# Attention of all 25 node tiles moved ahead of the FFN steps, with edge batches placed among it

**Profile.** The page is one execution under the profiler, slowest core; times in us unless marked ns, Lnnn a source line. Parts: engine busy times, 40 slices in busy tenths (PEclk is TensorE's granted clock), DMA queues, the critical chain, the costliest instruction groups (busy, mean ns, idle before and its releaser), DMA issues.

```text
span 2056.3 us, 26234 instructions
## 1 busy us (share of the span) xinstructions
PE 1638.3 (80%) x8793; PEld 1308.7 (64%) x8793; DVE 1416.8 (69%) x3269; ACT 919.0 (45%) x2454; POOL 1239.3 (60%) x984
## 2 busy tenths in 40 slices
PE   2988769999676799887767999876679989337998
PEld 1434358888433698874436898743468978227997
DVE  6776767766677678666776776577766655779613
ACT  0115326656443366564433665443345645014443
POOL 0417737788887378888773788887637884551100
PEclk9999879999888799998878999988789999668999
DMA  6675425555764256568452555675496594110002
GB/s 127 189 221 146 129 72 143 156 155 159 192 165 119 68 154 167 158 162 206 123 137 73 151 156 159 165 191 134 114 174 160 160 213 116 49 27 1 1 1 63
DMA packets 216029, 270.33 MB, mean 131 GB/s; under 512 B 119704, under 2 KB 164832, under 8 KB 215895
## 3 DMA queue, kind: packets, MB, share of 16 engines
q0 software_dynamic: 148128, 164.73, 32.2%
q1 hardware_dynamic: 67767, 103.93, 18.2%
HBM read 193.74 MB, written 73.90 MB: 130 GB/s over the span
## 4 chain that ended last, share of the span: by engine, by line
PE 35%; POOL 25%; DVE 22%; issue 9%; DMA 4%; ACT 3%; SPq 2%; DVEq 0%; ACTq 0%; POOLq 0%
POOL QWB L485 13%; POOL KV L492 12%; PE bank L1273 8%; PE bank L1282 8%; PE bank L1320 4%; PE bank L1299 4%; DMA KV<-kv_tab,src_i 3%; PE bank L1361 3%; DVE S L756 3%; PE bank L1338 3%; DVE QWB L712 2%; DVE L L718 2%; PE bank L1315 2%; DVE S L743 2%; PE bank L1257 2%
## 5 line engine op out<-in xcount | busy, mean ns | idle before, releaser
L485 POOL DMA_INDIRECT QWB<-q_tab,dst_i x400 | 529.0, 1323 | 238.9 <-DVE L L718 123.3
L492 POOL DMA_INDIRECT KV<-kv_tab,src_i x400 | 530.5, 1326 | 155.9 <-issue 116.7
L1282 PE MATMUL bank<-w_down,hg 128*125 128x256 f32 x2000 | 468.2, 389 | 0.0
L1273 PE MATMUL bank<-hT,w_big 128*128 128x125 f32 x4000 | 468.1, 275 | 0.0
L1273 PEld LDWEIGHTS bank<-hT,w_big 128*128 128x128 f32 x4000 | 457.9, 192 | 0.3
L1282 PEld LDWEIGHTS bank<-w_down,hg 128*125 128x125 f32 x2000 | 377.3, 193 | 54.7
L1117 ACT ACTIVATE hg<-bank,b_mix 128x125 f32<-128x125 f32 x800 | 226.8, 382 | 44.0 <-PE bank L1273 43.3
L1320 PE MATMUL bank<-w_qkv,hT 128*125 128x512 f32 x400 | 227.5, 699 | 0.0
L1315 PE MATMUL bank<-w_qkv,hT 128*125 128x256 f32 x400 | 126.0, 443 | 126.9 <-ACT hT L1107 92.2
L1133 ACT ACTIVATE L<-M 125x8 f32<-125x8 f32 x80 | 17.6, 219 | 395.4 <-DVE E L727 395.4
L712 DVE TENSOR_TENSOR QWB<-QWB,KV 125x1280 f32<-125x1280 f32 x80 | 118.9, 1486 | 92.7 <-DMA KV<-kv_tab,src_i 91.3
(11 more groups left out here) (215 smaller groups left out, 2217.2 us busy)
## 6 DMA issues: line engine op xcount, KB each, us to landing
log<-S SPq DMA_DIRECT2D x80, 595.0 KB
QWB<-q_tab,dst_i POOLq DMA_INDIRECT x400, 4.4
KV<-kv_tab,src_i POOLq DMA_INDIRECT x400, 5.5
log<-S SPq DMA_DIRECT2D x80, 69.1 KB
w_big<-in_L_mix_W SPq DMA_DIRECT2D x4, 1024.0 KB, 11.8
w_down<-in_L_mix_W SPq DMA_DIRECT2D x4, 1024.0 KB, 21.0
kv_tab<-kvs SPq DMA_DIRECT2D x5, 577.5 KB
xm<-in_x SPq DMA_DIRECT2D x5, 560.0 KB
```

Of the source, the lines that this page charges most:

```text
L485: gp.indirect_dma_start(out=Q[:, b % 2, t, :], out_offset=None, in_=q_tab, in_offset=bass.IndirectOffsetOnAxis(ap=dst_i[:, b * T + t:b * T ...
L492: gp.indirect_dma_start(out=KV[:, b % 2, t, :], out_offset=None, in_=kv_tab, in_offset=bass.IndirectOffsetOnAxis(ap=src_i[:, b * T + t:b * ...
L1273: ins = mm(psH(i, half)[:, k, :], w_big[:, c, (4 * half + k) * 128:(4 * half + k + 1) * 128], columns_in[:, c, :], start=(c == 0), stop=(c ...
L1282: ins = mm(psY(i), hg[:, i % 2, k, :], w_down[:, k, :], start=False, stop=(k == KC - 1))
```

**Timings so far.**

- time, median of 3 runs: 2044.65 us (2042.32 to 2062.05)
- the profiled execution's own time: 2058.09 us
- its span: 2056.3 us
- busy: PE, DVE, ACT, POOL: 1638.3 (80%), 1416.8 (69%), 919.0 (45%), 1239.3 us (60%)
- chain that ended last: PE 35%, POOL 25%, DVE 22%, issue 9%, DMA 4%
- L485 POOL gathers of queries, x400: 529.0 us, mean 1323 ns
- L492 POOL gathers of keys and values, x400: 530.5 us, mean 1326 ns
- L712, L718 DVE, logits half, x80 each: mean 1486 and 1481 ns
- L743, L756 DVE, sums half, x80 and x320: mean 1538 and 503 ns
- L1361 PE attention matmul, x400: 120.9 us, mean 431 ns

**Reference program.**

```python
def _gnn_layer(x, edge_index, ...):
    logits = jnp.einsum('ehd,ehd->eh', q[dst], k[src]) / jnp.sqrt(jnp.float32(D))
    seg_max = jax.ops.segment_max(logits, dst, num_segments=n)
    expv = jnp.exp(logits - seg_max[dst])
    denom = jax.ops.segment_sum(expv, dst, num_segments=n)
    attn = expv / denom[dst]
    agg = jax.ops.segment_sum(attn[:, :, None] * v[src], dst, num_segments=n)
...
def _forward(x, Wq, Wk, Wv, Wo, bo, ln1_g, ln1_b, W1, b1, W2, b2, ln2_g, ln2_b):
    for i in range(DEPTH):                      # DEPTH = 4
        h = _layernorm(x, ln1_g[i], ln1_b[i])
        x = x + _linear_attn(h, Wq[i], Wk[i], Wv[i], Wo[i], bo[i])
        h = _layernorm(x, ln2_g[i], ln2_b[i])
        x = x + (jax.nn.gelu(h @ W1[i] + b1[i], approximate=False) @ W2[i] + b2[i])
    return x
...
x = x + gnn(xn) + mix(xn)
x = x + ffn(layernorm(x))
```

**Modification.** AHEAD goes from 10 to 25 (NT), so "c" holds the attention of every tile and "f" holds none. Six edge halves per layer (after tiles 3, 7, 11, 15, 19 and 23) are in "c" instead of two, and each FFN step has one half, where tiles 4, 12 and 20 had two. The first layer works off 39 halves instead of 38, the next two 43 instead of 42 each, and the last layer what is left: 35 instead of 38, in which 8 FFN steps instead of 4 have no half. The order of transposes and the PSUM banks follow AHEAD: odd transposes of queries use bank 5, and attention products go round banks 6, 7 and 1 for all tiles.

```diff
-AHEAD = 10
+AHEAD = NT
@@ edge_table
         for i in range(AHEAD):
-            take(("c", L, i), int(i in (4, 9)))
+            take(("c", L, i), int(i % 4 == 3))
         for i in range(NT):
-            take(("f", L, i), 1 + int(i in (4, 12, 20)))
+            take(("f", L, i), 1)
@@ transposes
-        for i in range(AHEAD + 1):
+        for i in range(NT):
             add("q", L, i)
@@ scalar
                 for i in range(AHEAD):
-                    turned(("q", L, i + 1))
+                    if i + 1 < NT:
+                        turned(("q", L, i + 1))
                     edge_weights(EDGES["c", L, i])
@@ tensor
                 for i in range(AHEAD):
-                    turn_queries(i + 1)
+                    if i + 1 < NT:
+                        turn_queries(i + 1)
                     attention(i)
```

**Outcome.** Change in run time: +4.7%.

The changed kernel takes 2146.42 us (median of 4 runs, 2139.59 to 2158.38) against 2050.85 us before: a ratio of 1.0469, 95% interval 1.0388 to 1.0549. The profiled execution has a span of 2137.8 us, 81.5 us above that of before.

The account below looks back on a forecast made before the run. PE and POOL's gathers were taken as close limits in the FFN stage, the PE-ACT-DVE chain in attention. Per layer plus 50, minus 17, minus 5 or so: plus 28, plus 112 over four layers; 2155 us, range 2105 to 2195.

Parts of the forecast that it names:

- +50 us for the attention stage: Attention (c) stage, per layer: all 25 tiles and six edge halves there, 68 to 78 us instead of 23.
- -17 us for the FFN stage: FFN (f) stage, per layer: falls from about 212 us to 192 to 198 us.
- -5 us for the projections: Next a stage, per layer: 5 us or so shorter, because it starts with POOL less behind.
- 68 to 78 us: Attention stage: expected length instead of 23 us, with PE at most three tiles ahead and its products doubled by the low clock.
- DVE's program order: Attention stage: DVE stops the PE, ACT, DVE chain of tiles for edges and statistics, with nothing hidden behind FFN matmuls.
- 63 us of DVE's work: Attention stage: 25 tiles (20 us), five statistics groups (18 us), three logits and three sums halves (25 us).
- 192 to 198 us: FFN stage: expected length after the change; POOL at one half per step keeps it from falling further.
- The term for its gain: FFN stage: 15 steps without attention, 1.03 us plus about 0.2 us transpose each, some 16 us; stalls add a few us.
- about 212 us: FFN stage: its length before the change, as the prediction took it.
- a few us of stalls: FFN stage: what the three doubled edge halves add to the gain from moving attention out.

Follow-up runs that it names:

- even counts: The changed kernel without the edge half in step 0 of each FFN stage (38, 42 and 42 halves in the first three layers): 2088.62 us, ratio 1.0154.

**Why the prediction was right.**

The forecast was 2155 us, in a range of 2105 to 2195 us, from +50 us for the attention stage, -17 us for the FFN stage and -5 us for the projections of each layer. The measured time is 2146.4 us against 2050.9 us. The direction and part of the reason were right; that the number came so close was luck, because errors of opposite sign met in it.

**The main cause** of the 96 us has two parts, and the larger was not in the forecast. First, attention that cost little between the FFN's matmuls got a stage of its own, in which TensorE, ScalarE and VectorE wait for one another. Second, the number of background halves became odd, so that two FFN stages and two attention stages ended with a logits half (the half of an edge batch that multiplies queries and keys; the sums half weights the values). ScalarE has to take the weights from those logits before it may hand TensorE the next rows. Over four layers the attention stages grew from 93.5 to 286.5 us, by 193 us, and the FFN stages with the idle stretch behind them shrank by only 97 us, while no engine but PE was busy for longer, and PE by 16.5 us. The parts, taken one after the other:

- With six edge halves instead of two in the attention stage and 24 instead of 28 in the FFN stage, and the attention left woven in, the kernel took 2063.5 us against 2050.8 us, 13 us more. In layers 0 to 2 this part even pays: +17.3 us in the attention stage, -22.9 us in the FFN stage. Layer 3's attention stage is 21 us longer than the others, with a wait of 30.2 us for a store of edge sums that was issued behind bulk reloads.
- With the attention of the other 15 tiles moved as well, and still 24 halves in the FFN stage, the kernel took 2088.6 us, 25 us more. In layers 0 to 2 a tile cost 1.7 us in the attention stage and gave back 0.8 us in the FFN stage.
- With 25 halves in the FFN stage, which is the whole change and makes the counts odd, it took 2146.4 us, 58 us more. TensorE then idles 19.5 and 17.3 us behind the two FFN stages that end with a logits half, and 2.1 us behind the one that ends with a sums half, and the attention stages that end with a logits half take 73.6 and 79.9 us instead of 66.1 us. That the order is the cause and not the number was tested: with one half less in the projections, and still 25 in every FFN stage, all three FFN stages ended with a sums half, the stretch was 2.6 to 4.2 us, and the kernel took 2114.6 us. The 25th half itself costs some 3 us per layer.

Moved without the halves, the attention cost more: 2123.2 us against 2050.8 us. Per layer the attention stage rose from 23.4 to 48.6 us, 1.68 us for each of 15 tiles, and the FFN stage fell from 226.8 to 218.1 us, 0.58 us per tile (means of layers 0 to 2).

**Step by step.** That the attention stage would take 68 to 78 us was right in the mean: the stages took 66.8, 73.6, 66.3 and 79.9 us, 71.6 us on average, but only one of them lies in the range, and with even counts all four took 66.1 to 66.8 us. Its reason was half right. DVE's program order was said to be exposed; when 8 to 9 us of linked statistics operations per stage were taken from DVE, the stages became 1.9 to 7.7 us shorter, and DVE's wait for PE rose from 14.6 to 18.9 us in layer 0. DVE and PE hold the stage in turns. The forecast's 63 us of DVE's work were not all in the stage either: in layer 0 it lasts 66.8 us with 14.6 us of waits for PE, and the last sums half and the last statistics ran on beside the FFN's first matmuls. The attention matmuls' mean rose from 431 to 495 ns; the granted clock of these stages is 0.67 to 0.75, between half and full rate, that is 1.2 and 2.4 GHz, and an attention tile's four matmuls take 1.92 us in the slow stretches after PE's waits and 1.03 us once it has run on.

That the FFN stage would fall to 192 to 198 us was right for its matmuls: 192.6, 193.0 and 192.3 us. The term for its gain was mis-sized: "about 212 us" for the stage before was a reading of coarse windows, and it was 223 to 225 us, so the stage itself gave 30 to 33 us and not 17. Two errors stand inside that term. Fifteen tiles at 1.03 us and 0.2 us of transposes are 18.5 us and not 16; TensorE's busy time in the stage did fall by 18 to 21 us. And TensorE was taken to hold the stage, where GpSimd's gathers did: five of them with their issue time come to 8.1 us by the trace of before, and not to 7.7 us, against TensorE's 7.4 us per step, and 28 halves at 8.1 us are the 227 us that the stage took before. So attention moved alone gave only 8.7 us per layer, and the halves moved, called "a few us of stalls", gave 22.9 us.

What the forecast did not see is that 39 halves in the first layer and 43 in the next two are odd numbers. The idle stretches at the end of two FFN stages were 15 us longer each than before the change, and the attention stages that end with a logits half took 7.5 and 13.8 us more than they do with even counts. In the last of them ScalarE also waits 20.3 us for a store of edge sums, so not all of the 13.8 us need be the order. The relief of the projections was put at 5 us and was 0.8, 0.5 and 5.5 us in layers 1 to 3; as the projections of layer 0, ahead of which nothing changed, were 2.9 us shorter too, a relief is shown at most for the last layer. A gain set too low by 13 to 16 us per layer and waits of 7 to 15 us left out of each came close to cancelling, which is why the sum, +112 us forecast and +96 us measured, held. With even counts, where the unforeseen waits are absent, the kernel's 2088.6 us lie below the forecast's range.

**What made the wait.** At the end of the first FFN stage it is a late gather, seen through three engines: the products of the last logits half wait 11.1 us for the gathered keys, ScalarE waits for those logits ahead of the next layer's rows, and TensorE waits for the rows. When VectorE and ScalarE took the last rows first, the stretches fell to 1.1 us, but the projections behind them became 11.2 and 9.6 us longer and the kernel took 2139.8 us (ratio 1.0394 against 1.0469 of the change, with overlapping intervals): ScalarE then waited 11.5 us for the same logits one tile later. "Trainium Kernel Development and Optimization" of the Trainium skill says under "Key Constraints" that transfers issued by different engines run on the same 16 DMA engines and interleave. The trace agrees: in the 10 us of the wait the engines are busy for a share of 0.98, with the next FFN's weights among the gathers, against 0.59 in the last 48 us of the FFN stage. How much of the 11.1 us is due to the weight loads was not tried; the two logits halves before it, without such loads, waited 4.9 and 2.1 us.

**What to carry to other kernels.**

Work that hides between the matmuls of a stage which another engine holds may cost little there, and moved to a stage in which engines pass single tiles along it costs the whole round through the chain (here 0.6 to 0.8 us against 1.7 us per tile). When background work of two alternating kinds is dealt out by count, look at which kind falls on the last step of each stage, because one odd count can cost more than the rest of the change (here 58 us against 38 us), and changing one table entry tests it. Before claiming a gain, cut the stage at its first and last matmul: a cut 11 us off was most of the error in the FFN term. And compare the terms of a sum with the measured stages even where the total came out, since here large errors cancelled.

**What the runs showed of the hardware.**

A store that something waits for can be late when bulk reloads are issued ahead of it: in layer 3 of the kernel with only the halves moved, ScalarE waited 30.2 us for the store of an edge batch (595 KB and 69 KB) at a DMA share of 1.00, behind reloads of 2.8 MB each, and the stage took 61.9 us where the same stage of the other layers took 40.6 to 40.9 us. In the changed kernel the same wait was 20.3 us. In the kernel with even counts, with the same reloads and a DMA share of 0.92, there was no such wait and the stage took 66.1 us, like all others; its halves lie farther apart. That the reloads delayed the store is read from their order and the share; no kernel without the reloads was run.

Gathers issued one behind another at the end of the changed kernel's first FFN stage took 1.21 us each and 0.30 us of issue, with a longer one of 1.8 to 2.3 us about every fifth; in the mean of the kernel before, five of them with their issue came to 8.1 us.
